# Convolution phase of a two-layer transformer kernel: every engine's step reordered over new PSUM banks, and the choice of two experts made on the logits in a shorter chain

## The diff under test

It does five things, all within the convolution phase.

1. The order of the pieces within a round is new on every engine, pieces are split into halves, and each use of a PSUM bank has a bank of its own from a table. On GpSimd the bias of the output (a 128x1024 addition) moves behind the inverse deviation for layer 1's first normalisation.
2. All rounds are written out, where two of them ran in a hardware loop.
3. The choice of two experts works on logits minus their maximum, before the exponential: marks that are powers of two replace the orders and the arithmetic on them, so that the sum of the two marks names the pair. 13 linked steps lead to that sum, where 27 led to the pair marks; the softmax weights are made in three further steps, placed between the two halves of the modulation.
4. The exponential covers ten columns, and its table load comes with it as before.
5. The routing waits for the pair marks' own semaphore.

```diff
 def tensor_program, one step:
-proj 0,1; up 0-3; spec 0,1; up 4-7; x4T 0,1; x3T 0,1; out 0,1; logits; mod 0,1; back 0,1
+up 0,5,7,1,2; spec 0; up 3,4; spec 1; proj 0; x3T 0; proj 1; up 6; x4T 0,1; out 0,1; logits;
+mod 0,1; back 1,0; x3T 1
 def scalar_program, one step:
-gelu 0-3; normalise4 (8 tiles); gelu 4-7; copy x4T 0,1; copy x3T 0,1; copy out 0,1; exp
+gelu 0,1,7,2,5,3,4; normalise4 0,1; copy x4T 0,1; copy x3T 0; gelu 6; copy out 0,1; exp; copy x3T 1
 def gpsimd_program, one step:
-deviation4; out_bias; add_crossed 0,1; deviation3
+deviation4; add_crossed 0,1; deviation3; out_bias
 def vector_program:
+        def step(c):
+            add_back_even(c)
+            add_back_odd(c)
+            statistics4(c)
+            moments4(c)
+            normalise3(c, 0)
+            filter_spectrum(c, 0)
+            shift4(c)
+            filter_spectrum(c, 1)
+            add_bias(c, 0)
+            normalise3(c, 1)
+            add_experts(c)
+            add_bias(c, 1)
+            statistics3(c)
+            moments3(c)
+            take_logits(c)
+            pick_two(c)
+            name_pair(c)
+            multiply(c, 0)
+            weigh_two(c)
+            multiply(c, 1)
+            fold(c)
...
+    BANK = [7, 5, 4, 6, 2, 1, 6, 4, 0, 7, 2, 1, 4, 6, 0, 7, 3, 1, 0, 5, 0, 6, 4]
...
+        def take_logits(c):
+                chain(nc.vector.tensor_reduce(col(BEST), logits_now, AX.X, ALU.max))
+                nc.vector.tensor_tensor(soft[:, :, 0:E], logits_now, wide(col(BEST)), ALU.subtract).then_inc(done, 1)
+                copied(dve, c, "logits", 0)
+        def pick_two(c):
+                chain(nc.vector.scalar_tensor_tensor(out=mark[:, :, :], in0=below, scalar=0.0, in1=power,
+                                                     op0=ALU.is_equal, op1=ALU.mult))
+                chain(nc.vector.tensor_reduce(col(FIRST), mark[:, :, :], AX.X, ALU.max))
+                chain(nc.vector.tensor_tensor(one[:, :, :], mark[:, :, :], wide(col(FIRST)), ALU.is_equal))
+                chain(nc.vector.scalar_tensor_tensor(out=rest[:, :, :], in0=one[:, :, :], scalar=-1e38, in1=below,
+                                                     op0=ALU.mult, op1=ALU.add))
+                chain(nc.vector.tensor_reduce(col(DROP), rest[:, :, :], AX.X, ALU.max))
+                chain(nc.vector.tensor_tensor(mark[:, :, :], rest[:, :, :], wide(col(DROP)), ALU.is_equal))
+                chain(nc.vector.tensor_tensor(mark[:, :, :], mark[:, :, :], power, ALU.mult))
+                chain(nc.vector.tensor_reduce(col(SECOND), mark[:, :, :], AX.X, ALU.max))
+                chain(nc.vector.tensor_tensor(col(LATER), col(FIRST), col(SECOND), ALU.is_lt))
+                chain(nc.vector.tensor_tensor(soft[:, :, E], col(LATER), col(DROP), ALU.mult))
+                chain(nc.vector.tensor_tensor(soft[:, :, E + 1], col(DROP), soft[:, :, E], ALU.subtract))
+                nc.vector.tensor_tensor(col(CODE), col(FIRST), col(SECOND), ALU.add).then_inc(choice, 1)
+        def name_pair(c):
+                nc.vector.tensor_tensor(into, w.pair_code[:, :].unsqueeze(1).broadcast_to([P, GT, CL]),
+                                        col(CODE).unsqueeze(2).broadcast_to([P, GT, CL]), ALU.is_equal
+                                        ).then_inc(pairs_made, 2)
+        def weigh_two(c):
+                dve.wait_ge(soft_exp, q + 1)
+                chain(nc.vector.tensor_reduce(col(TOTAL), soft[:, :, 0:E], AX.X, ALU.add))
+                chain(nc.vector.reciprocal(col(TOTAL), col(TOTAL)))
+                chain(nc.vector.tensor_tensor(rows[q % 2][:, :, D:D + 2], soft[:, :, E:E + 2],
+                                              col(TOTAL).unsqueeze(2).broadcast_to([P, GT, 2]), ALU.mult))
```

More of the change, by code:

```diff
@@ L1513, in full @@
-    def full(eng, i, c, name, k, alone=False):
-        b, before = use(i, c, name, k)
-        (env.wait_alone if alone else lambda e, s, v: e.wait_ge(s, v))(eng, filled[b], before + 1)
+    MOD_STEPS, CHOICES, EXPONENTS = 6, 16, 13
+    USES = [("up", 0, M), ("up", 5, M), ("up", 7, M), ("up", 1, M), ("up", 2, M), ("spec", 0, Y),
+            ("up", 3, M), ("up", 4, M), ("spec", 1, Y), ("proj", 0, M), ("x3T", 0, L), ("proj", 1, M),
+            ("up", 6, M), ("x4T", 0, Z), ("x4T", 1, Z), ("out", 0, Y), ("out", 1, Y), ("logits", 0, Z),
+            ("mod", 0, M), ("mod", 1, M), ("back", 1, Y), ("back", 0, Y), ("x3T", 1, L)]
@@ new lines, in convolution_phase, with on, use @@
+    BANK = [7, 5, 4, 6, 2, 1, 6, 4, 0, 7, 2, 1, 4, 6, 0, 7, 3, 1, 0, 5, 0, 6, 4]
+    def on(c, lag):
+        return 0 <= c + lag < NSTEP
+    def use(c, name, k):
+        at_use = next(n for n, (x, part, _) in enumerate(USES) if (x, part) == (name, k))
+        b = BANK[at_use]
+        mine = [(n, lag) for n, (_, _, lag) in enumerate(USES) if BANK[n] == b]
+        before = 1
+        before += sum(on(q, lag) for q in range(-A, c) for _, lag in mine)
+        before += sum(on(c, lag) for n, lag in mine if n < at_use)
+        return b, before
@@ L1517, in full, with copied @@
+    def full(eng, c, name, k):
+        b, before = use(c, name, k)
+        eng.wait_ge(filled[b], before + 1)
         return bank[b], drained[b]
-    def copied(eng, i, c, name, k):
-        b, before = use(i, c, name, k)
-        env.wait_alone(eng, drained[b], before + 1)
+    def copied(eng, c, name, k):
+        b, before = use(c, name, k)
+        eng.wait_ge(drained[b], before + 1)
     def need(eng, s, value):
-        if not isinstance(value, int) or value > 0:
-            env.wait_alone(eng, s, value)
@@ L1529, in convolution_phase @@
[L1529 to L1539, removed]
+        if value > 0:
+            eng.wait_ge(s, value)
     by_seq = lambda a: a[:, :].rearrange("p (s d) -> p s d", s=GS)
+    bias = lambda a: a[:, :].unsqueeze(1).broadcast_to([P, GS, D])
@@ L1548, in tensor_program, with fill, transposes, each_seq @@
                              ).then_inc(filled[k], 1)
-        def fill(i, c, name, k):
-            b, before = use(i, c, name, k)
+        def fill(c, name, k):
+            b, before = use(c, name, k)
             pe.wait_ge(drained[b], before)
             return bank[b], filled[b]
[L1555 to L1571, removed]
+        def transposes(c, name, half, source):
+            dst, done = fill(c, name, half)
+            for t in range(4):
+                last = nc.tensor.transpose(dst[:, t * P:(t + 1) * P], source[:, half * 4 + t, 0:D], w.ident[:, :])
+            last.then_inc(done, 1)
+        def each_seq(c, name, k, left, right):
+            dst, done = fill(c, name, k)
             for s in range(GS):
@@ L1575, in each_seq @@
             last.then_inc(done, 1)
[L1577 to L1605, removed]
@@ new lines, in modulate @@
+        def modulate(c, t):
+            if on(c, M):
+                for k in range(8):
+                    copied(pe, c, "up", k)
+                dst, done = fill(c, "mod", t)
+                for s in range(GS):
+                    for f in range(HT):
+                        last = nc.tensor.matmul(dst[:, s * D:(s + 1) * D],
+                                                hT[:, f, token(s, t):token(s, t) + P], w.mod_w2[:, f, :],
+                                                start=(s == 0 and f == 0), stop=(s == GS - 1 and f == HT - 1),
+                                                skip_group_check=True)
+                last.then_inc(done, 1)
@@ new lines, in spectrum, with mix_channels, back @@
+        def spectrum(c, half):
+            if on(c, Y):
+                pe.wait_ge(mod_step, MOD_STEPS * (c + Y) + MOD_STEPS)
+                each_seq(c, "spec", half, lambda s: folded[:, half, s, :], w.dft[:, half, :])
+        def mix_channels(c, half):
+            if on(c, Y):
+                pe.wait_ge(spec_done, 2 * (c + Y) + half + 1)
+                each_seq(c, "out", half, lambda s: spec[:, half, s, :], w.out_w[:, :])
+        def back(c, half):
+            if on(c, Y):
+                copied(pe, c, "out", half)
+                dst, done = fill(c, "back", half)
+                nc.tensor.matmul(dst[:, :], w.back[:, half, :], out_spec[:, half, :], start=True, stop=True
+                                 ).then_inc(done, 1)
@@ new lines, in transpose3, with transpose4, logits @@
+        def transpose3(c, half):
+            if on(c, L):
+                pe.wait_ge(xn3_done, GT * (c + L) + 4 * half + 4)
+                transposes(c, "x3T", half, xn3)
+        def transpose4(c, half):
+            if on(c, Z):
+                pe.wait_ge(xn4_done, GT * (c + Z) + 4 * half + 4)
+                transposes(c, "x4T", half, rows[(c + Z) % 2])
+        def logits(c):
+            if on(c, Z):
+                dst, done = fill(c, "logits", 0)
+                copied(pe, c, "x4T", 0)
+                copied(pe, c, "x4T", 1)
@@ L1610, in step @@
                 last.then_inc(done, 1)
[L1611 to L1629, removed]
+        def step(c):
+            up(c, 0)
+            up(c, 5)
```

(240 more changed lines are left out.)

259 lines of the change are left out of this document (114 added, 145 removed).

## The computation

```python
# x: 32 sequences of 256 tokens, 128 channels
x_proj = xn @ in_w + in_b
h   = gelu(xn @ mod_w1 + mod_b1)              # 512 hidden
mod = h @ mod_w2 + mod_b2
y   = irfft(rfft(x_proj * mod) * rfft(kernel)) @ out_w + out_b
x   = x + y
logits = layernorm(x) @ gate_w.T              # 8 experts
scores = softmax(logits)
top_scores, sel = top_k(scores, 2)            # routed input is x * score
```

## Baseline

| | |
|---|---|
| time, median of 3 (lowest to highest) | 1388.4 us (1388.03 to 1390.56) |
| profiled execution: its own time | 1384.4 us |
| profiled execution: span | 1382.6 us |
| granted TensorE clock, mean | 0.922 |
| busy over the span: PE / DVE / ACT / POOL | 81% / 64% / 43% / 53% |
| ends of the expert choice (pair marks written) of the last six groups | 909.8, 939.9, 970.9, 1003.3, 1033.6, 1061.7 us start of the last step, and 1086.3 us for the last group |

### One profiled run, no edit

One profiled execution on the slowest core, in us unless ns is written; L12 is line 12 of the kernel. 1 busy time (PEld: TensorE's weight loads), 2 busy tenths in 40 slices (PEclk: granted clock), 3 DMA queues, 4 the chain that ended last, 5 costly groups with the idle time before them and its releaser, 6 DMA issues. The chain is left out here.

```text
span 1382.6 us, 32151 instructions
## 1 busy us (share of the span) xinstructions
PE 1120.5 (81%) x9138; PEld 835.0 (60%) x9139; DVE 889.5 (64%) x2521; ACT 599.0 (43%) x1398; POOL 737.3 (53%) x969
## 2 busy tenths in 40 slices
PE   1599999999999974888999879888883366299996
PEld 0477777777777642555666456767762134188885
DVE  4487888888888645323666367778775643066664
ACT  1166667676766551112444124444432111154442
POOL 5477777777787532772666323322111057555554
PEclk9899999999999987999999779899996589599998
DMA  9555656565656419841222162323010522333331
GB/s 207 134 128 136 144 139 150 137 149 140 149 141 148 117 32 287 248 131 38 80 75 75 35 185 62 93 91 96 16 32 16 139 72 104 104 96 107 100 98 43
DMA packets 174016, 154.72 MB, mean 112 GB/s; under 512 B 22713, under 2 KB 160684, under 8 KB 168704
## 3 DMA queue, kind: packets, MB, share of 16 engines
q1 hardware_dynamic: 161344, 132.39, 37.5%
q0 software_dynamic: 10560, 21.27, 4.5%
q10 hardware_dynamic: 2048, 0.27, 0.2%
HBM read 82.79 MB, written 67.53 MB: 109 GB/s over the span
## 5 line engine op out<-in xcount | busy, mean ns | idle before, releaser
L715 DVE TENSOR_REDUCE neg_max<-s 128x2 f32<-128x512 f32 (+1 forms) x384 | 246.0, 676 | 13.0 <-PE s L287 12.8
L504 ACT ACTIVATE probs<-st 128x512 f32<-128x512 f32 x384 | 215.6, 596 | 63.2 <-PE st L310 60.1
L774 POOL TENSOR_SCALAR_AFFINE_SELECT probs<-probs 128x512 f32<-128x512 f32 x256 | 158.9, 636 | 85.7 <-ACT probs L504 85.3
L287 PE MATMUL s<-Ks,Qs 128*128 128x128 bf16 (+1 forms) x1536 | 156.1, 225 | 34.2 <-DMA Qs<-zeros_bf 32.9
L1280 PE MATMUL e_gb<-e_gu,e_xsT 128*128 x522 | 178.6, 453 | 0.5 <-DVE e_h L1335 0.2
L310 PE MATMUL st<-Qs,Ks 73*128 73x256 bf16 (+1 forms) x1024 | 151.4, 251 | 3.3 <-DMA Qs<-shiftT 0.5
L287 PEld LDWEIGHTS s<-Ks,Qs 128*128 128x128 bf16 (+1 forms) x1536 | 116.1, 100 | 60.6 <-DMA Qs<-zeros_bf 25.0
L1139 POOL DMA_INDIRECT e_sorted_x<-e_stage,e_slot_i x128 | 123.4, 964 | 47.6 <-issue 33.8
L1317 ACT ACTIVATE e_gate<-e_gb,e_xs 128x128 f32<-128x128 f32 (+1 forms) x261 | 94.3, 397 | 113.4 <-PE e_gb L1280 113.4
L944 PE MATMUL e_r<-xT,e_shared_gu 128*128 (+1 forms) x192 | 97.4, 647 | 56.1 <-DVE logits L1086 27.4
L1240 POOL DMA_INDIRECT out<-e_ys,e_at x91 | 89.4, 983 | 76.8 <-issue 37.0
(11 more groups left out here) (206 smaller groups left out, 2185.6 us busy)
## 6 DMA issues: line engine op xcount, KB each, us to landing
Ks<-k_parts SPq DMA_DIRECT2D x96, 192.0 KB
Qs<-q_parts SPq DMA_DIRECT2D x96, 192.0 KB
e_sorted_x<-pad SPq DMA_DIRECT2D x8, 1560.0 KB, 9.2
e_xs<-e_sorted_x SPq DMA_DIRECT2D x41, 264.0 KB, 2.8
e_stage<-table SPq DMA_DIRECT2D x32, 264.0 KB, 5.0
k_parts<-parts SPq DMA_DIRECT2D x32, 192.0 KB, 2.1
q_parts<-parts SPq DMA_DIRECT2D x32, 192.0 KB, 2.4
e_xf<-e_sorted_x SPq DMA_DIRECT2D x22, 256.0 KB, 2.9
```

Source lines behind the costliest of these rows:

```text
L287: last = nc.tensor.matmul(dst[:, at:at + P], Qs[p][rows, h0 + h, t * P:(t + 1) * P], Ks[p][rows, h0 + h, k * P:(k + 1) * P], start=(at == ...
L504: nc.scalar.activation(probs[g][:, part * 512:(part + 1) * 512], st_bank[i % ST_BANKS][:, :], ACT.Exp, scale=scale).then_inc(exp_done, 1)
L715: nc.vector.tensor_reduce(by_tile[:, t, h1:h1 + nh], s_bank[i % S_BANKS][:, 0:nh * (t + 1) * P].rearrange("p (h k) -> p h k", h=nh), AX.X, ...
L774: nc.gpsimd.affine_select(out=tile, in_=tile, compare_op=ALU.is_ge, fill=0.0, base=0, pattern=[[0, GH], [1, P]], channel_multiplier=-1).th ...
```

## A guess before measuring

The prediction took a once-a-round ring of waits through all engines as the convolution's bound, with PE the bound afterwards. Losses of 18, 8 and about 4 us made 30 us, giving 1358 us, range 1347 to 1371 us.

## Timing with the edit

Run time went down by 2.6%.

The kernel after takes 1352.5 us (median of four runs, 1350.3 to 1353.9) against 1388.2 us before. The ratio is 0.9738, with a 95% interval of 0.9721 to 0.9755: 35.7 us or 2.6% faster. The same kernel timed again beside the experiments took 1348.5 us, ratio 0.9717 (0.9680 to 0.9754).

What follows compares the result with a forecast made beforehand.

Steps and rivals of the forecast that it cites:

- The ring, not an engine, was the bound: Convolution before: a once-a-round chain through all engines sets the 30.3 us round, with PE busy 26.2 us and DVE 20.6 us.
- So 3.3 us leave the ring: Choice of experts, 7.2 us before: 13 linked steps plus marks take 3.9 us, so the round's chain shortens by 3.3 us.
- The shift falls below 0.5 us: Shift on eight columns, 2.30 us beside GpSimd's output-bias addition, should drop below 0.5 us once that addition moves away.
- lands beside the choice and uses slack: GpSimd's output-bias addition and the three weight steps run beside the choice, using slack behind the modulation; no size given.
- A full round takes 27 to 28 us: Full convolution rounds after the change: PE becomes the bound and a round takes 27 to 28 us.
- the ring would come to about 25 us: The once-a-round chain of waits through all engines shrinks to about 25 us after the change, below PE's work.
- The sum: Whole gain: 18 us from five full rounds, 8 from the last two, about 4 before the first choice; together 30 us.
- The five full rounds were to lose 18 us: Five full convolution rounds, averaging 31 us before, lose about 3.6 us each, 18 us in all.
- The rounds up to the first choice were to lose 4 us: Convolution rounds ahead of the first choice of experts lose about 4 us together.
- The last two rounds: Final two convolution rounds, called pure chain, lose about 4 us each, 8 us together.
- Forecast of the other side: PE waits in program order for late halves, 5 us a round over six rounds, leaving 1392 us; slower 0.03, same 0.03.

## Review

### Why the prediction came out inside its range, and which of its steps failed

The forecast was 1358 us with a range of 1347 to 1371 us; 1352.5 us was measured. The direction and the mechanism hold, the size came from terms that were wrong in both directions, and that the total is so near is in part luck.

**Main cause.** Before the change a ring, a chain of waits through VectorE, GpSimd, ScalarE and PE that closes once a round, set each full round of the convolution, 30.3 to 33.2 us long, with no engine full. The new order with the new choice lets PE run almost without a gap: 25.3 of 25.6 us busy in a heavy round. The convolution fell from 305.2 to 263.1 us in the traces. Neither half does it alone. From a base of 303.0 us (old kernel, rounds written out) the new choice alone gave 286.1 us, the new order with its banks alone 288.0 us, both together 263.1 us: 16.9 and 15.0 us apart, 39.9 us together, so 8.0 us come only from having both. With one bank moved, the new order alone gave 284.7 us, and the part that needs both would be 4.7 us. In the timed medians the same picture is 0.9%, 0.7% and 2.6%. Within the new order, one piece was tried by itself: with GpSimd's output-bias addition put back to its old place the convolution took 11.4 us longer. How the rest divides over the order of the other pieces, the halves and the banks is not shown.

**The ring, not an engine, was the bound: right.** In the kernel before PE was busy 26.2 us and VectorE 20.6 us of a round of 30.3 us, and PE idled before the transposes in each of the five full rounds (engine, what it waited for, us in total, times, longest us):

```profile
PE c L1566 <- ACT xn L1649: 17.3, 5, 3.7
```

**"So 3.3 us leave the ring": right for the choice where nothing runs beside it, wrong for the ring.** The choice with the pair marks fell from 7.2 to 3.9 us in the two lighter full rounds and only to 5.9 to 6.0 us in the three heavy ones. With the choice alone changed, and its weight steps still ahead of the modulation, the way to the first modulation step was 2.8 us shorter, and a full round went from 31.1 to 29.3 us in the mean, some 2 us, since VectorE then waited 1.30 us for the second product of PE's modulation. The prediction named those 7.39 us beside the choice and did not ask when they would become the longer of the two branches.

**The shift falls below 0.5 us: right, and it mattered.** It took 0.15 to 0.16 us in the full rounds. With only GpSimd's bias addition put back, the shift again took 2.17 us, four of the five full rounds 27.0 us instead of 24.2 to 25.9 us, and the convolution 274.5 instead of 263.1 us. The two-tensor step on eight columns ended when GpSimd's addition ended. By the Trainium skill, "GPSIMD Engine Reference", § 1 Specifications, GpSimd's SBUF interfaces are shared with VectorE and contend with its instructions that have two SBUF inputs. By that rule, the trace agrees: 2.17 us beside the addition, 0.15 us without it.

**The bias addition "lands beside the choice and uses slack": half right.** It did land there, and stretched one step of the choice from 0.22 us to 2.26 to 2.34 us in the heavy rounds:

```profile
951.72 2.42 POOL L1972 TENSOR_TENSOR X<-X,out_b 128x1024 f32<-128x1024 f32 x1
951.96 2.26 DVE L1885 TENSOR_TENSOR c_mark<-c_mark,power 128x64 f32<-128x64 f32 x1
```

That ate the wait for the modulation, and left VectorE with little to spare: it is busy 24.4 of 25.6 us there, some 2 us of them in this one stretched step.

**"A full round takes 27 to 28 us": this is the step that failed.** PE did become the bound, but a heavy round is 25.6 us. (That the ring would come to about 25 us, below PE's work, fits this, but the trace after cannot show the ring's own length, as PE hardly waits in it.) The 26.2 us of busy PE in the old round were taken for its work, and they were read at a granted clock of 0.94. Over the same five rounds PE was busy 136.4 us before, at a mean clock of 0.92, and 124.2 us after, at 1.00, with nearly the same matmuls, 809 records against 814 (25.33 + 25.25 + 25.34 + 23.50 + 24.81 us). The view of busy time, all five rounds of the kernel before in one stretch:

```profile
874.67:1033.56 158.89, 136.41 (x814) 107.97 (x814) 121.73 (x408) 72.81 (x132) 41.80 (x31) 0.92 0.18 55
```

It is the clock that makes the difference, and not the gaps as such. Two rounds of the kernel with the new order and the old choice show it:

```profile
903.51:932.55 29.04, 25.26 (x164) 19.72 (x164) 26.47 (x90) 15.20 (x27) 8.57 (x7) 1.00 0.30 93
932.55:963.13 30.58, 28.60 (x164) 22.04 (x164) 26.22 (x90) 15.08 (x27) 8.57 (x7) 0.89 0.23 71
```

In the first PE idles 3.8 us and yet its busy time is 25.26 us, what it is in a round without gaps; in the second the same number of matmuls is busy for 28.60 us at 0.89. The transposes of the kernel before show it in one group: behind a wait of 3.28 us they took 3.67 us, where the kernel with the new choice alone has 2.01 us for the same 16, behind a wait of 3.25 us.

```profile
988.10 3.67 PE L1566 MATMUL c<-ident,xn 128*128 128x128 f32 x16 [3.28 <-ACT xn L1649]
```

The mean of 0.92 means that PE fell to its level of 1.2 GHz at times. By the Trainium skill, "TensorE: Matmul & The Clock Gate", Part 1, the gate sets the clock by how busy the engine has recently been. By that rule, the trace agrees in direction: the granted clock is 1.00 in all five full rounds after, and 0.90, 0.95, 0.95, 0.89 and 0.94 in the five before, where PE idled up to 3.7 us ahead of the transposes. But a pause of that length did not always lower it: with the new choice alone, PE waited 3.3 us ahead of the transposes in every full round, and the clock was 1.00 in two of them and 0.94 in three. What decides between the two is not shown.

**The sum.** Three terms made up the forecast gain of 30 us. The five full rounds were to lose 18 us and lost 32.0 us (158.9 to 126.9 us). Of the 14 us missing, 4 lie in the start value: the five rounds averaged 31.8 us before, not 31. (The 31 fits the four rounds from the mark given as 909.8 us, which stands at 907.8 us, to 1033.6 us, without the round of 33.2 us ahead of them.) The other 10 lie in the round after, 25.4 us in the mean and not 27.4. The rounds up to the first choice were to lose 4 us and lost 5.4 us.

**The last two rounds "lose about 4 each": one of two.** The last went from 24.7 to 21.0 us, the one before it only from 28.1 to 27.0 us, together 4.8 us where 8 were forecast. The one before the last still has a modulation, and VectorE waited 1.53 us for PE's second product between the pair marks and the folding. What held back the rest was not traced.

**What made the total nearly right.** The convolution lost 42 us in the trace, 12 more than forecast. In the same trace the parts before and behind it were 9.3 and 2.3 us longer. By medians the gain is 35.7 us, and 39.0 us beside the second set of runs. How much of the late start is scatter was not settled: the convolution began at 790.4 and 787.3 us in two traces of the kernel after, and at 778.2 to 782.2 us in six traces of the kernel before and of variants. Four of these variants have the two added loads of constants too, so those are not the reason.

**Forecast of the other side: not seen.** No wait of 5 us a round arose from the program order. PE's waits ahead of matmuls between 880 and 1005 us add up to 2.5 us, the longest 0.9 us; before they added up to 18.2 us, the longest 3.7 us. Its sum was also off: a gain of 30 us that is eaten leaves the 1388 us of before, not 1392.

### What to carry to other kernels

Where a ring over several engines sets a round, list its branches with their lengths: shortening one pays only until the next branch closes the ring (here 2.8 us off the way through the choice gave some 2 us, as 7.4 us of modulation ran beside it), and a reorder that lets one engine run through pays only if its partner has the time as well. Take an engine's work for a bound from a stretch at full clock, not from its busy time in a slow round whose clock was lower: here 26.2 us were read at 0.94 in a round whose matmuls took 24.8 us at 1.00. Place long GpSimd additions beside steps of VectorE that can be late, not beside the short step that the next engine waits for.

### What the runs showed of the hardware that was not expected

A VectorE instruction of two small SBUF tensors took as long as the GpSimd addition that ran at the same time: 0.15 us became 2.17 to 2.30 us (8 columns) and 0.22 us became 2.26 to 2.34 us (64 columns) beside an addition of 2.35 to 2.42 us. Beside GpSimd's inverse deviation on 128x8, which took 1.65 us, such steps kept their 0.22 us. VectorE products with one PSUM input beside a GpSimd addition of 128x512 were not stretched: 0.68 us for 128x512, in the kernel after. A group of four normalisation steps with one tensor input (128x128 each) took 3.75 us beside the longer addition, and 1.7 us in the rounds where it did not meet it.
